# Writing out all eight blocks of a gated-recurrence and expert layer in place of a loop of two passes

### What is the reference?

```python
def attn(x, Wi, Wf, Wg, Wo, g):
    f_raw = x @ Wf
    i = silu(x @ Wi) * sigmoid(-f_raw)
    a = sigmoid(f_raw)
    o = scan(a, i)                       # o[t] = a[t] * o[t-1] + i[t] along the sequence
    gate = x @ Wg
    o = o * rsqrt(mean(o * o) + 1e-5) * g * (gate * sigmoid(gate))
    return o @ Wo

def ffn(x, W, gate_w, A, B):             # 8 experts of rank 16
    topk_w, topk_idx = top_k(softmax(x @ gate_w.T), 2)
    wmat = 16.0 * one_hot_sum(topk_idx, topk_w / topk_w.sum())
    h = einsum("th,erh->etr", x, A) * wmat.T[:, :, None]
    return x @ W.T + einsum("etr,eor->to", h, B)

x = x + attn(layernorm(x), Wi, Wf, Wg, Wo, g_norm_weight)
x = x + ffn(layernorm(x), W, gate_w, A, B)
```

### Which lines change?

`flow` calls the step eight times with plain numbers, on every engine. Every semaphore value and every DMA address becomes a constant; `is_block` no longer has to ask whether a block's number is one. The operations, their order on each engine and the values waited for stay as they are.

```diff
-            return b is not None and isinstance(b.j, int) and b.j == j
+            return b is not None and b.j == j
...
-        def flow(eng, step):
-
-            b0, b1, b2 = Block(0, 0, 0), Block(1, 1, 0), Block(2, 0, 1)
-            step(None, b0, b1)
-            step(b0, b1, b2)
-            with eng.Fori(1, NBLK // 2 - 1) as k:
-                step(Block(2 * k - 1, 1, k - 1), Block(2 * k, 0, k), Block(2 * k + 1, 1, k))
-                step(Block(2 * k, 0, k), Block(2 * k + 1, 1, k), Block(2 * k + 2, 0, k + 1))
-            b5, b6, b7 = (Block(NBLK - i, (NBLK - i) % 2, (NBLK - i) // 2) for i in (3, 2, 1))
-            step(b5, b6, b7)
-            step(b6, b7, None)
-
-        LAST = Block(NBLK - 1, 1, NBLK // 2 - 1)
+        BLOCKS = [Block(j, j % 2, j // 2) for j in range(NBLK)]
+
+        def flow(step):
+
+            for j in range(NBLK):
+                step(BLOCKS[j - 1] if j > 0 else None, BLOCKS[j], BLOCKS[j + 1] if j + 1 < NBLK else None)
+
+        LAST = BLOCKS[-1]
...
-                    sp.dma_start(out[b.par, bass.ds(b.tb * TOK + n * P, P), :], out_tile(b, n)).then_inc(s_out[n % 2], 16)
+                    sp.dma_start(out[b.par, b.tb * TOK + n * P:b.tb * TOK + (n + 1) * P, :], out_tile(b, n)).then_inc(s_out[n % 2], 16)
...
-            flow(pe, step)
+            flow(step)
```

More of the change, by code:

```diff
@@ L327, in step @@
                     store_out(prev)
-            flow(sp, step)
+            flow(step)
             store_out(LAST)
@@ L383, in step @@
                                             ALU.pow).then_inc(s_rstd2, 1)
-            flow(pool, step)
+            flow(step)
         @block.scalar
@@ L529, in step @@
                     act.wait_ge(s_hw, prev.j + 1)
-            flow(act, step)
+            flow(step)
             expert_inputs(LAST)
@@ L834, in step @@
                     dve.wait_ge(s_hwt, prev.j + 1)
-            flow(dve, step)
+            flow(step)
             expert_inputs(LAST)
```

### Where does the old version spend its time?

How to read it: one execution, slowest core, us unless ns; L and a number is a source line. 1 busy time by engine, 2 the same in 40 slices (tenths; PEclk the granted TensorE clock), 3 DMA queues, 4 the chain that set the end, 5 groups by cost and what they waited for, 6 DMA issues and landing times.

```text
span 546.3 us, 7437 instructions
## 1 busy us (share of the span) xinstructions
PE 521.4 (95%) x2598; PEld 443.0 (81%) x2598; DVE 440.3 (81%) x858; ACT 242.5 (44%) x490; POOL 68.5 (13%) x75
## 2 busy tenths in 40 slices
PE   7997799999999999999979999999999999999997
PEld 7885588998878887888758888799887898778887
DVE  6888999799678995899658998589976899587574
ACT  3653215321973239541665415933189222973020
POOL 3065220003000120001100011000210003000110
PEclk8999899999999999999989999999999999999999
DMA  7730021110401122002400124010140110000202
GB/s 269 259 127 33 7 98 57 40 41 37 154 1 40 59 76 99 1 40 77 154 2 1 38 77 154 1 39 6 72 155 0 40 58 21 1 0 2 77 2 77
DMA packets 15649, 34.00 MB, mean 62 GB/s; under 512 B 1664, under 2 KB 1664, under 8 KB 15488
## 3 DMA queue, kind: packets, MB, share of 16 engines
q1 hardware_dynamic: 15616, 33.61, 17.2%
HBM read 25.18 MB, written 8.42 MB: 62 GB/s over the span
## 4 chain that ended last, share of the span: by engine, by line
PE 46%; issue 22%; DVE 18%; ACT 10%; POOL 1%; DMA 1%; SPq 0%; DVEq 0%; POOLq 0%; ACTq 0%
PE psum_m L847 6%; PE psum_m L848 6%; PE psum_m L849 6%; ACT stats_bc L418 3%; PE psum_i L847 3%; PE psum_i L849 2%; PE psum_i L848 2%; PE psum_f L847 2%; PE psum_f L849 2%; PE psum_f L848 2%; PE psum_g L847 2%; ACT outb L418 2%; PE psum_g L848 2%; PE psum_g L849 2%; PE psum_t L847 2%
## 5 line engine op out<-in xcount | busy, mean ns | idle before, releaser
L847 PE MATMUL psum_i<-xnT_h,wproj_h 128*128 128x512 f32 x128 | 52.2, 408 | 13.5 <-DVE value L606 13.5
L847 PE MATMUL psum_m<-wffn_h,x2T_h 128*128 128x324 f32 x188 | 59.1, 314 | 0.0
L848 PE MATMUL psum_m<-wffn_l,x2T_h 128*128 128x324 f32 x188 | 58.3, 310 | 0.0
L849 PE MATMUL psum_m<-wffn_h,x2T_l 128*128 128x324 f32 x188 | 58.2, 310 | 0.0
L606 DVE TENSOR_TENSOR value<-psum_i,value 128x512 f32<-128x512 f32 x32 | 22.1, 690 | 42.1 <-ACT value L441 36.2
L847 PE MATMUL psum_f<-xnT_h,wproj_h 128*128 128x512 f32 (+1 forms) x132 | 51.6, 391 | 0.8 <-DVE xnT_l L590 0.7
L849 PE MATMUL psum_f<-xnT_h,wproj_l 128*128 128x512 f32 (+1 forms) x132 | 51.2, 388 | 0.0
L848 PE MATMUL psum_f<-xnT_l,wproj_h 128*128 128x512 f32 (+1 forms) x132 | 51.1, 387 | 0.0
L848 PE MATMUL psum_i<-xnT_l,wproj_h 128*128 128x512 f32 x128 | 51.0, 398 | 0.0
L849 PE MATMUL psum_i<-xnT_h,wproj_l 128*128 128x512 f32 x128 | 51.0, 398 | 0.0
L847 PE MATMUL psum_g<-xnT_h,wproj_h 128*128 128x512 f32 x128 | 50.9, 397 | 0.0
(11 more groups left out here) (174 smaller groups left out, 1273.7 us busy)
## 6 DMA issues: line engine op xcount, KB each, us to landing
x_seq<-in_x SPq DMA_DIRECT2D x7, 1024.0 KB, 5.4
xT<-in_xT SPq DMA_DIRECT2D x7, 1024.0 KB, 7.7
out<-outb SPq DMA_DIRECT2D x28, 256.0 KB, 2.0
stats_bc<-stats_row SPq DMA_DIRECT2D x7, 512.0 KB, 3.7
xn<-in_wffn SPq DMA_DIRECT2D x2, 648.0 KB, 5.1
x_seq<-in_x SPq DMA_DIRECT2D x4, 256.0 KB, 4.1
x<-in_wo SPq DMA_DIRECT2D x1, 1024.0 KB, 6.3
out<-x SPq DMA_DIRECT2D x4, 256.0 KB, 2.0
```

The costliest lines, as they stand in the source:

```text
L847: nc.tensor.matmul(dst, lh, rh, start=start and t == 0, stop=False)
L848: nc.tensor.matmul(dst, lh, rl, start=False, stop=False)
L849: last = nc.tensor.matmul(dst, ll, rh, start=False, stop=stop and t == len(terms) - 1)
```

### How fast was the old version?

| | |
|---|---|
| time, median of 3 runs | 545.98 us (545.75 to 547.07) |
| profiled execution's own time | 548.13 us |
| its span in the trace | 546.3 us |
| instructions | 7437 |
| TensorE matmuls busy | 521.4 us (95%) |
| VectorE busy | 440.3 us (81%) |
| ScalarE busy | 242.5 us (44%) |
| GpSimd busy | 68.5 us (13%) |
| mean granted TensorE clock | 0.989 |
| instruction queues of the DMA | q8: 15 packets, 0.25 MB; q14: 18 packets, 0.15 MB |

### What was predicted before the run?

The prediction took TensorE to bound the middle of the kernel. From 545.98 us it subtracted 4.3 for VectorE's wait after the jump and 0.2 for register arithmetic, giving 541.5 us, range 540.3 to 543.8.

### What happened to the run time?

Change in run time: -0.82%.

| | before | after |
|---|---|---|
| time, median of 6 runs | 545.94 us (545.45 to 547.78) | 542.79 us (541.17 to 543.08) |
| ratio after / before | | 0.9918, 95% interval 0.9902 to 0.9933 |
| profiled execution's own time | 548.13 us | 542.75 us |
| its span | 546.3 us | 541.0 us |
| instructions | 7437 | 7184 |

The medians differ by 3.15 us. The ratio on record stands for 0.0082 * 545.94 = 4.5 us (3.7 to 5.4 us); how it was formed from the runs is not on record, and the means of the six runs each differ by 3.9 us.

A forecast was written before the change was run, and what follows sets the result against it.

The forecast's parts named there:

- VectorE's unexplained idle time: Start of VectorE's block 4: 5.91 us idle, once in the run, read as fetching its code again after the jump back.
- It costs 4.3 us net: Step from block 3 to block 4: 68.63 us against 64.33, a net loss of 4.3 us that the change removes.
- Register arithmetic: Before waits in the four loop blocks: removing it gives at most 0.3 us, most being hidden under queued work.
- The longer straight program runs dry nowhere: Program longer by two blocks: code is fetched ahead as in the blocks already written out, so no new wait.
- The sum, 541.5 us: Whole kernel: 545.98 - 4.3 for the jump's wait - 0.2 for register arithmetic, giving 541.5 us.
- its rival: VectorE or ScalarE runs dry of code at two new places, each 4.3 us, one saved: 550.3 us; slower: 0.03.

### Why was the prediction right?

The main cause of the outcome is one jump of one engine. VectorE, at the end of the first of its two passes, had to get the code of the pass again, and stood idle for 5.91 us while it came; that made one block's step 68.63 us instead of 64.27. With the loop back on VectorE alone, everything else written out, the kernel took 546.68 us, as long as before (ratio 0.9999); with the loop on every engine except VectorE it took 541.23 us, a ratio of 0.9915, the whole gain of the change (0.9918).

- *VectorE's unexplained idle time is the jump back.* Right. It is there with the loop put back on VectorE alone (5.84 us before `value`), and gone in the kernel that differs from that one in VectorE's program only (0.45 us, and those put down to ScalarE). What it waited for is read from the packets of code on an instruction queue: two arrive within the wait in the kernel before and with the loop on VectorE alone, and `value` starts about 2 us after the second. The Trainium skill states this too, in "Runtime: NRT & Kernel Launch", section "Instruction fetch mechanics": straight code is fetched ahead, and a taken branch to code outside what the engine holds makes it wait for a DMA fetch. The trace agrees, with 5.91 us for that wait. The Trainium skill's page "Advanced Engine Details and Errata", section "Control Flow Timing", gives about 51 ns for a branch that is always taken and about 108 ns for one with a comparison, which no run here shows; by those figures alone the jump would have been worth nothing, so they aren't the price of a jump whose target has to be fetched.
- *It costs 4.3 us net.* Right in amount: the step lost 4.36 us in the trace. The prediction read the amount off the steps and told it as TensorE's loss, a wait of 3.08 us and slow matmuls behind it, less a shorter wait later. The slow matmuls did not set it: there were 7 of them, one every 0.43 us instead of every 0.23, in the kernel before and 14 with the loop on VectorE alone, and the step was 68.63 and 68.52 us. What sets the pace is VectorE and ScalarE together. From VectorE's first product `value` of the block to that of the next chunk, 10.86 us pass in both these kernels, and also with the inputs issued later, where TensorE did not wait for the first product at all; without VectorE's jump it is 12.09 us, since ScalarE is busy with other work when the scan behind the first product is done (until 272.72 us, the scan ending at 271.40). So 12.09 - 10.86 = 1.23 us of a late product cost nothing. The product came 275.04 - 268.66 - 0.91 = 5.47 us late (0.91 us is what the kernel before was already behind at rr of block 3), and 5.47 - 1.23 = 4.2 us are left; with the inputs issued later it came 2.15 us late, and 0.9 us were left of a measured 1.0.
- *Register arithmetic is worth 0.3 us at most.* Right in size. The other steps of the loop went down by 0.10, 0.09 and 0.06 us. With the loop on VectorE alone these steps are at 64.36 and 64.41 us, and with it on the four other engines at 64.26 and 64.25, against 64.27 with no loop: this is VectorE's too, and on the others it was worth nothing.
- *The longer straight program runs dry nowhere.* Right. No idle time of VectorE is put down to "issue" after the change, and no step between rr of blocks 2 and 6 is longer than 64.27 us. The instruction queues moved 20 and 16 packets instead of 15 and 18.
- *The sum, 541.5 us.* The ratio 0.9918 gives 0.9918 * 545.94 = 541.5 us; the median was 542.79, 1.3 above, within the range of 540.3 to 543.8. The predicted gain of 4.5 us stands beside 4.58 us in the traces from rr of block 1 to the end, so the size of the terms is not at fault. All six runs, 541.17 to 543.08 us, lie within the range. What scatters is the start, in which the kernels are equal: rr of block 1 began at 123.81 us before and at 123.09 after, and at 122.89, 121.82, 121.35 and 121.23 in the four other profiled runs, whatever they had as a loop. In the profiled run after, TensorE's clock was granted at 0.66 on average from 40 to 50 us, right behind an idle time of 3.22 us, and in the one before at 1.00 over the same stretch, though TensorE had stood idle as long there (3.23 us); rr of block 1 came latest of all in the kernel before all the same, so this stretch does not explain the order of the starts, and their cause stays open. The runs after fell into two groups, 541.2 to 541.6 us at a mean clock of 0.997 and 542.8 to 543.1 us at 0.990 to 0.994.

What the prediction did not see is why the fetch took so long. It took the 4.3 us for the price of any such jump, also in its rival; over half of the idle time, and three quarters of what reached the end, was a collision. The 2 MB of inputs of the next block start to move at about 266.5 us, and from 268 to 272 us these kept the DMA engines busy all the time (104% by the DMA view, whose share can pass 100%). With VectorE's loop kept and the inputs issued only behind the jump, the idle time was 2.59 us instead of 5.84, and the step cost 65.28 - 64.27 = 1.0 us instead of 68.52 - 64.27 = 4.25; the kernel took 543.56 us, a ratio of 0.9947 to before. The same delay of the inputs in the written-out kernel changed nothing (64.28 us for the step). That the first packet of code queued behind packets of the inputs is the reading that fits the times (with the inputs out of the way it came about 3 us earlier in relation to VectorE's work, and the distance to the second packet stayed 2.5 us); the queue itself was not observed, nor was it settled why the second packet took no longer with the engines full.

### What carries over to other kernels?

Look for idle time put down to "issue" once per pass of a loop, on the engine that others wait for, with packets on an instruction queue beside it; that is the price of the jump, and the length of one step against its neighbours says what of it reaches the end. Unrolling only that engine is enough: here VectorE's share of the change was all of it. Where code must stay a loop, keep large loads from starting just ahead of the jump. To put the jump where the engine has slack should help too, but was not tried. And ask what the late result holds up next: here it was ScalarE's work for the following chunk, while TensorE's waits and slow matmuls, which are easier to see, did not set the amount.

### What did the runs show of the hardware that was not expected?

- A load of data just ahead of a jump lengthens the wait for code. With the DMA engines 104% busy by the view of 268 to 272 us, VectorE's wait was 5.8 to 5.9 us, and 2.59 us with the inputs out of the way.
- The queue that served VectorE's jump (q14) moved packets of 8 KB (18 packets, 0.15 MB, in the kernel before), about 2.5 us apart at the jump, and `value` started about 2 us after the second. In straight code most of them come singly, tens of us apart. The Trainium skill, "Runtime: NRT & Kernel Launch", section "Instruction fetch mechanics", speaks of refills in blocks of 16 KiB; on this queue the packets have half of that, and the measurement decides. The other instruction queue (q8) had 15 packets in 0.25 MB, which agrees with 16 KiB each.
- The jump back of TensorE, the engine that bounds the kernel and has the longest program, was free: with its loop and without VectorE's, it was busy for 68.75 of the 70 us from 230 to 300 us. The traces point to the reason. q8 brought 15 packets wherever TensorE and the three others had the loop and 20 wherever they were written out, whatever VectorE had, so it is read here as TensorE's queue. In the kernel before it brought none between 240 and 390 us, while the second pass of TensorE's loop ran from 261 to 394 us, and 5 in the same stretch in the kernel after. q14 brought 6 there in the kernel before. So TensorE seems to have run its second pass on code that it still held, and VectorE could not; how much code each can hold was not measured.
- The first blocks, the same in all kernels here, take up to 2.6 us more or less from one profiled run to the next, more than half of the change's effect.
